# A transformer layer on one core: output projection as float16 halves, outputs turned by transposing transfers

### What does this kernel compute?

```python
h = layernorm(x) * (1 + ca) + sa
q, k, v = split(h @ w_qkv)                    # 16 heads of 16
attn = softmax(causal(q @ k.T / 16))
x = x + ga * ((attn @ v) @ w_o)               # ga guarded: sign(ga) * max(|ga|, 0.25)
h = layernorm(x) * (1 + cb) + sb
x = x + gb * (shared_ffn(h) + routed_ffn(h))  # 8 experts, 2 per token
```

### Which lines change?

The weights `w_o` are scaled by 64 and split once by GpSimd into a float16 high half and the float16 rest; the guarded gate `ga` is divided by 64 in exchange. For each quarter batch a new step `osp` takes the place of `ot`: ScalarE writes the high half of the normalised outputs into `rows16`, GpSimd the rest beside it, and SyncE issues two transposing transfers from there into `o_feat`, which overlays `feat`. The step `op` then makes three float16 products for each of two feature blocks (high x high, high x low, low x high) in place of one float32 product. `rows16` is also the staging of the rows for the router and of the next batch's input, so waits are added. The two PSUM banks of each `ot` go back to the pool, and all five lists of steps and of PSUM banks are replaced by new ones. Cut to its core:

```diff
-        scores:5 scores:6 up:-2:5 ot:0 max:1:7 scores:7 values:2 values:3 max:1:8 max:1:9 turn_out:0 normalise:0 ot:1 values:4 values:5 raw:1
-        scores:8 max:1:10 scores:9 max:1:11 scores:10 max:1:12 max:1:13 max:1:14 op:0 rest:0 up:-1:0 up:-1:1 up:-1:2 up:-1:3 up:-1:4 turn_out:1 normalise:1
...
+        scores:3 up:-2:1 up:-2:2 up:-2:3 scores:4 osp:0 osp:1 max:1:5 max:1:6 up:-2:4 up:-2:5 scores:5
+        scores:6 scores:7 turn_out:-1 normalise:-1 max:1:7 values:0 values:1 max:1:8 max:1:9 raw:0 osp:2 osp:3 turn_out:0
+        scores:8 values:2 values:3 normalise:0 values:4 values:5 max:1:10 raw:1 scores:9 scores:10 max:1:11 max:1:12 max:1:13 op:0 max:1:14 up:-1:0 rest:0
...
-        down:-1:1 down:-1:2 load_x:1 ot:0 ot:1 xr:1 tup:0 store:-1 tlo:0 xr:2 tup:1 tlo:1 op:0 rest:0 var:0 xr:3 tup:2 ty:0 xr:4 norm2:0:0 tlo:2 tup:3 tlo:3
...
+        fetch:4 fetch:5 values:-4 values:-3 fetch:6 values:-2 fetch:7 down:-2:0 osp:0 values:-1 xr:0 osp:1 osp:2 down:-2:1 down:-2:2 xr:1 raw:-1 turn_out:-1
+        normalise:-1 osp:3 down:-1:0 down:-1:1 down:-1:2 load_x:1 tup:0 tlo:0 store:-1 xr:2 tup:1 tlo:1 op:0 rest:0 var:0 ty:0 ty:1 xr:3 tup:2 norm2:0:0 xr:4
+        tup:3 tlo:2 tlo:3 norm2:0:1 xr:5 halves:0 tup:4 ty:2 xr:6 op:1 rest:1 tup:5 ty:3 tlo:4 tlo:5 xr:7 tup:6 ln:0 var:1 ty:4 xr:8 ty:5 tlo:6 norm2:1:0
...
-        wo_sb = sb("wo_sb", [P, NF, D], F32)
+        wo_sb = sb("wo_sb", [P, 2, NF, D], F16)
...
+        wo_in = v_last[:, :, :].rearrange("p t d -> p (t d)").rearrange("p (f n) -> p f n", f=NF)
+        o_feat = feat[:, :, :].rearrange("p f n -> p (f n)").bitcast(F16).rearrange("p (a f n) -> p a f n", a=2, f=NF)
...
+            def turn_o(f, c):
+                sp.wait_ge(o_low, f * O_SPLIT + c + 1)
+                sp.wait_ge(feat1_low, at_half(min(f + 1, B - 1), 1))
+                if past(f):
+                    sp.wait_ge(op_full, at_half(f - 1, 1))
+                for t in range(2 * c, 2 * c + 2):
+                    sp.dma_start_transpose(o_feat[:, :, :, t * P:(t + 1) * P].rearrange("p a f n -> p (a f) n"),
+                                           rows16[:, t, 0:2 * D]).then_inc(o_in[c // 2], 16)
...
+                            sp.wait_ge(o_in[1], b * TURNED)
...
+            def split_wo():
+
+                pool.wait_ge(weights_in, 16 * 4)
+                gp.tensor_scalar(wo_in, wo_in, W_SCALE, None, ALU.mult).then_inc(wo_ready, 1)
+                pool.wait_ge(wo_ready, 1)
+                gp.tensor_copy(wo_sb[:, 0, :, :], wo_in).then_inc(wo_ready, 1)
+                pool.wait_ge(wo_ready, 2)
+                gp.tensor_tensor(wo_sb[:, 1, :, :], wo_in, wo_sb[:, 0, :, :], ALU.subtract).then_inc(wo_ready, 1)
+
+            def o_rest(f, c):
+
+                pool.wait_ge(o_high, f * O_SPLIT + c + 1)
+                t = slice(2 * c, 2 * c + 2)
+                gp.tensor_tensor(rows16[:, t, D:2 * D], o_tok[:, t, :], rows16[:, t, 0:D], ALU.subtract).then_inc(o_low, 1)
...
-                    elif kind == "ot":
-                        act.wait_ge(ot_full, at_half(f, at[0]))
-                        act.wait_ge(feat1_low, at_half(min(b, B - 1), 1))
-                        sc.activation(feat[:, at[0], :], buffer_of(v, ("ot", at[0]))[:, 0:1024], ACT.Copy).then_inc(ot_ready, 1)
+                    elif kind == "osp":
+                        c = at[0]
+                        act.wait_ge(o_ready, at_step(f, STEPS - NQ + c))
+                        act.wait_ge(head_turned, at_half(min(b, B - 1), 1))
+                        if past(f):
+                            act.wait_ge(listed_done, at_half(f - 1, 1) * LISTED)
+                        sc.activation(rows16[:, 2 * c:2 * c + 2, 0:D], o_tok[:, 2 * c:2 * c + 2, :], ACT.Copy).then_inc(o_high, 1)
...
-                for m, idx in ((0, 0), (1, 3)):
+                for m, idx, size in ((0, 0, 1.0 / W_SCALE), (1, 3, 1.0)):
...
-                        if at[0] == 0 and tail:
-                            dve.wait_ge(ot_full, at_half(f, 1))
+                        if 0 <= at[0] < O_SPLIT and tail:
+                            dve.wait_ge(o_low, f * O_SPLIT + at[0] + 1)
...
-                        turn(take(b, v, ("ot", at[0])), o_tok, at[0], o_ready, lambda t: at_step(f, STEPS - 1), ot_full)
                     elif kind == "op":
                         h = at[0]
                         to = take(b, v, ("op", h))
-                        pe.wait_ge(ot_ready, at_half(f, 1))
+                        pe.wait_ge(o_in[h], (f + 1) * TURNED)
+                        if v == "second":
+                            pe.wait_ge(wo_ready, 3)
                         for t in range(4):
-                            for i in range(NF):
-                                last = mm(to[:, t * D:(t + 1) * D], feat[:, i, (4 * h + t) * P:(4 * h + t + 1) * P], wo_sb[:, i, :],
-                                          start=(i == 0), stop=(i == NF - 1))
+                            for x in range(len(W_PART)):
+                                for i in range(NF):
+                                    last = mm(to[:, t * D:(t + 1) * D], o_feat[:, A_PART[x], i, (4 * h + t) * P:(4 * h + t + 1) * P],
+                                              wo_sb[:, W_PART[x], i, :], start=(x == 0 and i == 0), stop=(x == len(W_PART) - 1 and i == NF - 1))
```

More of the change, by code:

```diff
@@ L126 @@
[L126 to L134, removed]
@@ new lines @@
+        scores:4 values:0 values:1 raw:0 max:1:7 scores:5 max:1:8 share:0 share:1 qk:2 values:2 values:3 values:4 values:5 raw:1
+        scores:6 max:1:9 max:1:10 scores:7 scores:8 scores:9 max:1:11 max:1:12 max:1:13 scores:10 turn_out:0 normalise:0
+        scores:11 max:1:14 max:1:15 scores:12 max:1:16 max:1:17 share:2 share:3 mods values:6 shifts:1 max:2:0
+        scores:13 values:7 values:8 values:9 values:10 values:11 raw:2 max:2:1 max_turn:1 turn_out:1
+        scores:14 scores:15 scores:16 guards qk:3 scores:17 turn_out:2 normalise:1 normalise:2 values:12 values:13
@@ new lines @@
+        scores:18 values:14 max:2:2 max:2:3 max:2:4 values:15 values:16 values:17 scores:19 scores:20 max:2:5 max:2:6
+        scores:21 values:18 values:19 raw:3 scores:22 max:2:7 max:2:8 max:2:9 zero:0 zero:1 values:20 values:21 raw:4
+        scores:23 scores:24 scores:25 max:2:10 scores:26 max:2:11 max:2:12 max:2:13 values:22 values:23 gates_out share:4
+        scores:27 scores:28 turn_out:3 scores:29 values:24 values:25 raw:5 max:2:14 scores:30 scores:31 load_x1 normalise:3 values:26 values:27 max:2:15
@@ new lines @@
+        turn_out:4 normalise:4 max:2:16 max:2:17 values:28 scores:32 values:29 scores:33 turn_out:5 normalise:5
+        scores:34 scores:35 shifts:2 max:3:0 max:3:1 max_turn:2 scores:36 values:30 scores:37 scores:38 values:31 values:32 spread1:0 raw:6 spread1:1
+        values:33 values:34 scores:39 scores:40 max:3:2 turn_out:6 scores:41 values:35 max:3:3 share:5
+        scores:42 scores:43 norm1 values:36 values:37 values:38 values:39 raw:7 scores:44 scores:45 turn_out:7
+        scores:46 max:3:4 turn:0 turn:1 normalise:6 normalise:7 max:3:5 values:40 values:41 max:3:6 values:42 values:43 max:3:7 max:3:8
@@ new lines @@
+        scores:47 values:44 values:45 raw:8 raw:9 zero:7 scores:48 max:3:9 max:3:10 max:3:11 share:6 qk:0
+        scores:49 scores:50 values:46 values:47 values:48 max:3:12 zero:2 scores:51 scores:52 max:3:13
+        scores:53 max:3:14 scores:54 scores:55 turn_out:8 turn_out:9 normalise:8 normalise:9 max:3:15 max:3:16 max:3:17 values:49 values:50 values:51
+        values:52 values:53 values:54 shifts:3 share:7 share:8 raw:10 scores:56 scores:57 scores:58 values:55 values:56 max:0:0 max:0:1 max_turn:3 qk:1
@@ new lines @@
+        values:57 scores:59 scores:60 max:0:2 values:58 values:59 raw:11 max:0:3 scores:61 scores:62 max:0:4 zero:5 zero:4
+        scores:63 scores:64 max:0:5 max:0:6 scores:65 zero:8 scores:66 values:60 max:0:7 scores:67 max:0:8 share:9 values:61 values:62 values:63 max:0:9
+        turn_out:10 normalise:10 raw:12 v:0 values:64 values:65 scores:68 max:0:10 scores:69 turn_out:11 raw:13 normalise:11 max:0:11
+        scores:70 scores:71 max:0:12 max:0:13 load_gates scores:72 scores:73 values:66 values:67 zero:6
@@ L151 @@
[L151 to L155, removed]
@@ L164 @@
[L164 to L167, removed]
@@ new lines @@
+        scores:0 scores:1 scores:2 scores:3 max:1:7 scores:4 max:1:8 scores:5 scores:6 turn_out:-1 osp:2 normalise:-1 load_x:1 max:1:9 max:1:10 max:1:11
+        max:1:12 values:0 values:1 raw:0 max:1:13 max:1:14 osp:3 op:0 rest:0 turn_out:0 var:0 qk:2
+        scores:7 scores:8 norm2:0:0 norm2:0:1 values:2 values:3 normalise:0 values:4 values:5 raw:1 max:1:15
+        scores:9 scores:10 values:6 values:7 max:1:16 scores:11 values:8 max:1:17 values:9 shifts:1 values:10 halves:0
+        scores:12 scores:13 scores:14 values:11 scores:15 max_turn:1 scores:16 scores:17 raw:2 max:2:0 values:12 values:13
@@ new lines @@
```

(78 more changed lines are left out.)

218 lines of the change are left out of this document (79 added, 139 removed).

### Where does the old version spend its time?

The page is one execution under the profiler, slowest core; times in us unless marked ns, Lnnn a source line. Parts: engine busy times, 40 slices in busy tenths (PEclk is TensorE's granted clock), DMA queues, the critical chain, the costliest instruction groups (busy, mean ns, idle before and its releaser), DMA issues. The chain is left out here.

```text
span 1995.5 us, 46385 instructions
## 1 busy us (share of the span) xinstructions
PE 1812.4 (91%) x17118; PEld 1038.0 (52%) x17118; DVE 1584.7 (79%) x4431; ACT 993.2 (50%) x1330; POOL 819.8 (41%) x825
## 2 busy tenths in 40 slices
PE   5778889899999999999998999999999999989986
PEld 2233435444554455545454545454545677778664
DVE  7999979787988798879877987888898387655665
ACT  1467555554655565546554655565555533222321
POOL 1012144324323432444243424342424388868654
PEclk8688999998999999999998999999999999999998
DMA  4245521302121302121212121212113489999897
GB/s 138 85 161 144 209 67 37 84 7 62 47 50 49 92 22 54 46 87 32 62 36 78 31 52 47 81 37 65 39 44 103 155 114 145 144 166 138 175 279 223
DMA packets 219450, 183.99 MB, mean 92 GB/s; under 512 B 142544, under 2 KB 190168, under 8 KB 218080
## 3 DMA queue, kind: packets, MB, share of 16 engines
q1 hardware_dynamic: 192448, 144.77, 28.1%
q0 software_dynamic: 26592, 36.00, 10.0%
q10 hardware_dynamic: 192, 0.26, 0.1%
HBM read 57.82 MB, written 70.44 MB: 64 GB/s over the span
## 5 line engine op out<-in xcount | busy, mean ns | idle before, releaser
L1081 ACT ACTIVATE arena<-pair 128x1024 f32<-128x1024 f32 (+1 forms) x640 | 574.1, 939 | 292.5 <-PE pair L1787 275.3
L1271 DVE CUSTOM_DVE_ANT_0 pair<-pair,mask 128x512 f32<-128x512 f32 (+3 forms) x1024 | 472.5, 520 | 70.7 <-PE pair L1763 55.3
L1824 PE MATMUL pair<-feat_parts,ffn_sb 128*128 128x512 f16 x1536 | 391.5, 392 | 11.8 <-DMA feat_parts<-rows 9.2
L895 POOL TENSOR_SCALAR_AFFINE_SELECT arena<-arena 128x512 f32<-128x512 f32 x256 | 164.4, 657 | 542.5 <-ACT arena L1081 541.3
L1265 DVE TENSOR_REDUCE max_part<-pair 128x2 f32<-128x1024 f32 x256 | 312.5, 1221 | 25.7 <-PE pair L1763 24.3
L1809 PE MATMUL pair<-arena,v_sb 128*32 128x256 f32 (+1 forms) x5120 | 314.4, 369 | 7.0 <-issue 3.0
L1763 PE MATMUL pair<-arena 48*128 48x512 f16 (+3 forms) x1536 | 210.9, 342 | 59.1 <-DVE max_part L1271 15.4
L958 POOL DMA_INDIRECT sum<-arena,feat x142 | 229.8, 1618 | 82.9 <-issue 38.1
L1787 PE MATMUL pair<-arena 50*128 50x256 f16 (+1 forms) x2560 | 217.3, 268 | 24.5 <-ACT arena L1081 7.4
L1824 PEld LDWEIGHTS pair<-feat_parts,ffn_sb 128*128 128x128 f16 x1536 | 136.1, 100 | 187.9 <-issue 48.6
L964 POOL TENSOR_TENSOR hidden<-silu_h,hidden 128x512 f16<-128x512 f32 x128 | 151.9, 1200 | 195.2 <-ACT hidden L1114 194.7
(11 more groups left out here) (204 smaller groups left out, 2151.3 us busy)
## 6 DMA issues: line engine op xcount, KB each, us to landing
arena<-parts SPq DMA_DIRECT2D x380, 64.0 KB, 2.2
sum<-feat_parts SPq DMA_DIRECT2D x9, 1024.0 KB, 6.9
rows<-x SPq DMA_DIRECT2D x8, 1024.0 KB, 5.6
x_sb<-x SPq DMA_DIRECT2D x16, 512.0 KB, 6.5
sum<-norm SPq DMA_DIRECT2D x14, 512.0 KB, 3.4
ffn_parts<-hidden SPq DMA_DIRECT2D x8, 768.0 KB, 4.3
arena<-ffn_parts SPq DMA_DIRECT2D x8, 768.0 KB
x_sb<-ffn_w SPq DMA_DIRECT2D x6, 768.0 KB, 5.8
```

What stands on the lines that cost most here:

```text
L895: gp.affine_select(p, p, [[0, GH], [1, P]], ALU.is_ge, 0.0, 0, -1).then_inc(masked, 1)
L1081: sc.activation(to[:, :, lo:QC], of[:, :, lo:QC], ACT.Exp, scale=SCALE / QK_SCALE ** 2).then_inc(exp_done, 1)
L1271: last = vec.tensor_tensor_reduce(scored, scored, mask[:, 512 - nk:], scale=1.0, scalar=NEG, op0=ALU.add, op1=ALU.max, accum_out=max_part[ ...
L1824: last = mm(to[:, 0:512], w_up[s][W_PART[i]][:, f, m * RH + h * P:m * RH + (h + 1) * P], feat_parts[:, A_PART[i], f, c * 512:(c + 1) * 512 ...
```

### How long did it take before?

| what | before |
|---|---|
| median of 3 runs | 1991.4 us (1987.02 to 1999.29) |
| profiled execution: own time, span | 1997.45 us, 1995.5 us |
| granted TensorE clock, mean | 0.958 |
| TensorE (PE) matmul busy | 1812.4 us, 91% |
| VectorE (DVE) busy | 1584.7 us, 79% |
| ScalarE (ACT) busy | 993.2 us, 50% |
| GpSimd (POOL) busy | 819.8 us, 41% |

### Faster or slower?

About level: a run takes 0.48% more time than it did.

The changed kernel takes 1999.24 us (median of 26 runs, 1989.38 to 2006.57) against 1989.0 us of the kernel before (26 runs, 1978.29 to 2002.71): ratio 1.0048, 95% interval 1.0033 to 1.0064. It is half a per cent slower, not 1% faster.

A forecast was written before the change was run, and what follows sets the result against it. TensorE was taken to bound the kernel where the change acts. From 1991 us, 25 of saved TensorE time came off and 7 of transfer waits were added, about 1972; the order might hide some, so 1970 us, range 1943 to 1996.

The forecast's parts named there:

- The bound: One looped batch: TensorE, busy 184.48 of 195 us, bounds the kernel, so time leaving it comes off the span nearly whole.
- The removal and its size: Per batch: 1.91 us of turns gone, two projections from 3.62 to 2.79 us; 3.6 us less TensorE, 25 over seven batches.
- The sum 1991 - 25 + 7: Whole kernel: 1991 us, less 25 of TensorE time, plus 7 of transfer waits, given as about 1972 us.
- The turning transfers: Before the projection: eight per batch, issued in 1.27 us, landed in 8.6; some 7 us of added TensorE waits.
- The strongest way to slower: First projection of each batch stands for one whole 8.6 us landing, eight times: 69 us lost against 25, about 2035 us.
- The end counted as nothing: Eighth batch, 1580 to 1608 us, just ahead of a stretch with DMA engines 0.97 busy: no gain counted.
- The order read as neutral: New order of everything: left unpriced, read as neutral with a wide spread.

### Why was the prediction wrong?

The main cause, stated outright: the TensorE time that was saved in the passes lay off the path that sets their length, which at eight of the ten projections of the looped passes runs over VectorE, so the passes gained some 8 us (4 to 12) in place of 25; and the same change in the end stage, where it was counted as nothing, cost some 17 us (13 to 22). With the end stage alone put back the kernel takes 0.9960 (0.9941 to 0.9979) of the time before; with the change in full, 1.0048 (1.0033 to 1.0064).

- **The bound.** The step that failed first: TensorE is busy 184.48 of 195 us in a looped pass, so what leaves it should come off the span nearly whole. It doesn't. With half of the old projection's products left out, as much TensorE time as the change saves and nothing else altered, the kernel took 0.9982 of the time before (0.9962 to 1.0001), 3.6 us less. With 32 of the 48 new products left out the ratio was 1.0040 (1.0019 to 1.0061), against 1.0048 with all of them. In the changed kernel VectorE is busy 31.80 of 32.10 us around the first projection of one pass, 30.3 to 31.8 around all ten of the looped passes, and the chain of the work that ended last holds none of these ten. In the kernel before, neither engine was full in the like stretch (VectorE 28.37, TensorE 29.63 of 31.90 us): the mean over a pass hid that they waited for each other. The trace of before held a far better price: VectorE's own waits for the projection were 9.9 us in the five looped passes and 11.2 us in the whole kernel, and with half of the products gone even these were not gained in full. Price the saved time at the waits that it ends, and the forecast gain is some 11 us, ahead of any cost.

The Trainium skill bears on this reading: "Perfetto Trace Analysis", section "Identifying the Most-Contended Engine", says that matmul busy share is no good measure of how close TensorE is to roofline. No run here measures that limit. Its section "Optimization Strategy" says that the most-contended engine can change over a kernel's regimes. This case agrees: in the changed kernel VectorE is busy 31.80 of 32.10 us around that projection, and 824.51 of 975.00 us over the five passes.

- **The removal and its size.** (The sum 1991 - 25 + 7 is 1973 and not 1972; nothing hangs on it.) Right for the operations themselves: the projection went from 3.62 to 2.78 us, and 1.91 us of turns per batch are gone. But TensorE's busy time fell by 10.1 us in the whole kernel (1812.4 to 1802.3). In the five looped passes the same products of the change kept it busy for 916.96 us in their new order and for 904.39 us in the old one, so part of the removal was used up by the order.

- **The turning transfers.** Expected as a cost of some 7 us at the projection: not found there. The projection never waited for one, and TensorE's waits for the other transposing transfers went from 15.3 to 13.0 us. The strongest way to slower, 2035 us, had the first projection of each batch stand for one landing of 8.6 us. That time was misread: it belongs to eleven stores that read the same tile, the trace of before has no landing of the transposing transfers, and the new ones landed in 2.5 us (median). They show elsewhere, on SyncE's queue, which issues in the order of its program: at the start of the end stage eight turns stood over 14.4 us of it among the loads of the first expert tiles. The fifth tile's load was issued 26.4 us after the last exponential, against 19.6 us with the old end put back, and TensorE stood 3.42 us for it. How much of the longer end this makes is open. The price per transfer was known (1.27 us); whose issue it would delay was not asked.

The Trainium skill's page "VectorE: DVE Perf Modes", section "The three transpose paths", gives 390 ns for a 128x128 turn on TensorE and 1309 ns by the transposing transfer, both in bf16. The traces agree in direction, not in size: sixteen float32 turns of 128x128 on TensorE took 1.91 us, 0.12 us each, and a transfer that turns four float16 blocks of 128x128 took 1.26 us of SyncE's issuing, 0.31 us for each block.

- **The end counted as nothing.** The step that failed second. "DMA engines 0.97 busy" was taken to mean that TensorE's time is free there; what was not asked is what the change adds to the queues and to GpSimd in that stage. In the traces the end went from 423.0 to 438.1 us, and with the old end back in its place, the passes left as changed, to 423.3. Two delays in it are shown, the loads behind the turns, and the last hidden half that the new list put behind the last tile's two scatter-adds on GpSimd, 4.2 us. What each is worth is not settled: with this one step moved back the ratio was 1.0030 (1.0015 to 1.0045), not clear of the change's 1.0048, while the end in its one trace took 424.7 us with the turns still there. The granted clock was 0.95 in that stage after and 0.97 before, worth up to 9 us if TensorE set the pace throughout (0.05 x 438 - 0.03 x 423, an estimate from those rows), and it differs between runs of the same list: the run with a third of the products, with the new end, had 431.4 us there at 0.97.

- **The granted clock.** Not in the prediction, and open. Every kernel that was tried had a lower mean granted clock than the kernel before on the same chip: on one chip 0.963 before, 0.959 with half the old products and 0.956 with the one step of the end moved back; on the other 0.960 before, 0.956 with the end put back and 0.952 with a third of the new products. The 18 executions of the kernel before on the first chip go from 1979.41 us at 0.969 to 1993.79 us at 0.958, 1.3 us for each 0.001. By that rate, an estimate from these executions, half the old products and the end put back lost some 5 us each by the lower clock, and would have gained some 9 and 13 us at an equal one: more, and still far from 25. Whether the clock fell because TensorE had less to do, no run tells.

- **The order read as neutral.** It was not: with the new operations in the old lists the kernel took 1.0110 of the time before, with their own lists 1.0048. The old lists put the split ahead of the end of the scatter from the same buffer, and ScalarE waited 2.79 us for it at the start of one pass; yet in that trace the five passes were no longer than before (977.2 against 978.6 us), and the end was (435.2 against 423.0). The order served the operations, but could not make the saved TensorE time count.

### What carries over to other kernels?

Before pricing what leaves an engine, look for who waits for that very instruction: in an interleaved kernel the waits that an operation ends, here 11.2 us in the whole kernel, are nearer to its price than its busy time, of which some 25 us were to be saved, or the engine's mean share. Leaving out as much gave 3.6 us. To leave out as much of the same work in the old kernel tests the premise of a change before the change is built. Compare stretches of two traces only where the difference is larger than that between two executions of the same steps, here up to 12 us in five passes. And a change made in every stage needs a price in every stage: the stage in which it saves nothing is the one in which its queue slots and its order cost.

### What did the runs show of the hardware that was not expected?

The kernel before took 1986.52 us on one chip and 2001.19 on another, 0.7% apart; this is more than the change itself, so only ratios against runs on the same chip can be compared. The turning transfer, 128 tokens of 512 float16 values, reached its destination 2.5 us after its issue in the median of the changed kernel (2.4 to 9.7). Issues that follow one another took 1.26 us each, yet two of them at the start of the end stage spanned 5.84 us; what held the second was not tried. After TensorE had stood still for 4.25 us, the granted clock of its next 4.0 us was 0.57 and its last 96 products took 12.3 us; with one step of the end's list moved it stood for 1.59 us, the clock was 1.00, and the same products took 10.65 us.
